# T as four quarter-array products on TensorE, with x copied in three batches an iteration

## The edit

A 128x128 weight that was block-diagonal over the two samples is replaced by four 64x64 products, one for each pair of row half r and column half e of the array. A quarter with r = e reads the sample's x from xbd; one with r != e reads xsw, a new copy of x with the two samples' halves exchanged. The results go to two banks by row half (ps_t2), so that a_sb and a_tab are half as large, and sample 1 has its heads in the other order, which the weights wv, wres and perm_id follow. T moves behind the AV product in TensorE's order. x is brought to xbd and xsw in three batches an iteration (chunks 0 and 1, 2 and 3, 4) of four transfers each, where each chunk had two; the first batch is issued at the end of the iteration before. ps_xt shrinks from two banks to one, and x is turned and copied to xt in three lumps in step u = 3, instead of two lumps in steps 3 and 4.

```diff
-XT_LUMPS = [(0, 5), (5, 5)]
+XT_LUMPS = [(0, 4), (4, 3), (7, 3)]
 BK_LUMPS = [(0, 3), (3, 3), (6, 4)]
+X_LOADS = [(0, 2), (2, 4), (4, 5)]
+X_LOAD_OF = [0, 0, 1, 1, 2]
 BUF3 = [0, 1, 2, 0, 1]
 AGO3 = [2, 2, 5, 3, 3]
 NB3 = [2, 2, 1]
...
-        ps_t, ps_s, ps_pt, ps_v, ps_y, ps_bk = (
+        ps_s, ps_pt, ps_v, ps_y, ps_bk, ps_xt = (
             ctx.enter_context(nc.psum_tensor(n, [P, 512], F32))
-            for n in ("ps_t", "ps_s", "ps_pt", "ps_v", "ps_y", "ps_bk"))
-        ps_xt = ctx.enter_context(nc.psum_tensor("ps_xt", [P, 2, 512], F32))
-
-        a_banks = [(ps_xt[:, 0, :], ps_xt[:, 1, :]), (ps_y, ps_bk)]
+            for n in ("ps_s", "ps_pt", "ps_v", "ps_y", "ps_bk", "ps_xt"))
+        ps_t2 = ctx.enter_context(nc.psum_tensor("ps_t2", [P, 2, 512], F32))
+        ps_t = ps_t2[:, 0, :]
+
+        a_banks = [(ps_t2[:, 1, :], ps_xt), (ps_y, ps_bk)]
...
-        a_tab = sb("a_tab", [P, D, H, 2, E])
         xbd = sb("xbd", [P, U, PC, 2, F])
-        a_sb = sb("a_sb", [P, U, H, 2, E])
+        xsw = sb("xsw", [P, U, PC, F])
+        a_sb = sb("a_sb", [P, U, H, E])
...
         a_in = [sem(f"a_in{b}") for b in range(U)]
-        xbd_in = [sem(f"xbd_in{b}") for b in range(U)]
+        xb_in = [sem(f"xb_in{g}") for g in range(len(X_LOADS))]
...
             for s in range(2):
-                sp.dma_start(wv[s * E:(s + 1) * E, :], w_v).then_inc(S["wvr_in"], 16)
-                for h in range(H):
-                    c0 = h * E + s * HD
+                for r in range(H):
+                    h = r ^ s
+                    c0 = r * E + s * HD
+                    sp.dma_start(wv[s * E:(s + 1) * E, r * HD:(r + 1) * HD],
+                                 w_v[:, h * HD:(h + 1) * HD]).then_inc(S["wvr_in"], 16)
                     sp.dma_start(wres[s * E:(s + 1) * E, c0:c0 + HD],
                                  w_res[:, h * HD:(h + 1) * HD]).then_inc(S["wvr_in"], 16)
...
+            def load_x(t, g):
+
+                lo, hi = X_LOADS[g]
+                p0 = chunk(t, lo) % (U * ITS * 2) * PC
+                for s in range(2):
+                    mine, other = slice(s * E, (s + 1) * E), slice((1 - s) * E, (2 - s) * E)
+                    px = bass.ds(p0, (hi - lo) * PC)
+                    sp.dma_start(xbd[mine, lo:hi, :, s, :].rearrange("p u q j -> p (u q) j"), xt[mine, px, :]
+                                 ).then_inc(xb_in[g], 16)
+                    sp.dma_start(xsw[mine, lo:hi, :, :].rearrange("p u q j -> p (u q) j"), xt[other, px, :]
+                                 ).then_inc(xb_in[g], 16)
+
             def body(t, on):
                 for u in range(U):
                     if "front" in on:
...
                         c = chunk(t, u)
                         ge(sp, S["t_mm"], c - 4)
                         d = sp.value_load(gdom[0:1, bass.ds(c, 1)], min_val=0, max_val=D - 1)
-                        sp.dma_start(a_sb[:, u, :, :, :].rearrange("p h s e -> p (h s e)"),
-                                     a_tab[:, bass.ds(d, 1), :, :, :].rearrange("p a h s e -> p (a h s e)")
+                        sp.dma_start(a_sb[:, u, :, :].rearrange("p h e -> p (h e)"),
+                                     a_tab[:, bass.ds(d, 1), :, :].rearrange("p a h e -> p (a h e)")
                                      ).then_inc(a_in[u], 16)
-
-                        if u == 0 and "xt_on" in on:
-                            sp.wait_ge(S["xt_ev"], t * 2)
-                        ge(sp, S["s_mm"], c - 4)
-                        ge(sp, S["v_mm"], c - 4)
-                        for s in range(2):
-                            r = slice(s * E, (s + 1) * E)
-                            sp.dma_start(xbd[r, u, :, s, :], xt[r, pairs(c), :]).then_inc(xbd_in[u], 16)
+                    if "front" in on and u == 1:
+                        ge(sp, S["v_mm"], (t - 5) * U - 1)
+                        load_x(t, 1)
+                    if "front" in on and u == 2:
+                        ge(sp, S["v_mm"], (t - 5) * U)
+                        load_x(t, 2)
                     if u == 0 and "bk" in on:
                         j = t - 11
...
                         sp.wait_ge(S["y_ev"], (j // ITS + 1) * (U * ITS))
                         sp.dma_start(yst[:, :, :], yt[:, bass.ds(j % ITS * FI, FI),
                                                       bass.ds(j // ITS % 2 * NP, NP)]).then_inc(S["y_in"], 16)
-
-            over(sp, {"front": FRONT, "xt_on": (0, NI + 1), "seventh": (6, 7), "bk": BK, "first bk": (11, 12)}, body)
+                    if "ahead" in on and u == 4:
+
+                        if "front" in on:
+                            sp.wait_ge(S["v_mm"], (t - 5) * U + 2)
+                        if "xt_on" in on:
+                            sp.wait_ge(S["xt_ev"], (t + 1) * 3)
+                        load_x(t + 1, 0)
+
+            over(sp, {"ahead": (4, NI + 4), "front": FRONT, "xt_on": (4, NI), "seventh": (6, 7), "bk": BK,
+                      "first bk": (11, 12)}, body)
...
-            nc.gpsimd.memset(wres[:, :], 0.0)
-            link(nc.gpsimd.memset(a_tab[:, :, :, :, :], 0.0))
+            link(nc.gpsimd.memset(wres[:, :], 0.0))
...
-            link(nc.vector.tensor_copy(perm_id[:, :].rearrange("p (s h d) -> p s h d", s=2, h=H),
-                                       ident[:, :].rearrange("p (h s d) -> p s h d", h=H, s=2)))
+            for s in range(2):
+                for h in range(H):
+                    y0 = (h ^ s) * E + s * HD
+                    link(nc.vector.tensor_copy(perm_id[:, s * E + h * HD:s * E + (h + 1) * HD], ident[:, y0:y0 + HD]))
...
-                for s in range(2):
-                    for h in range(H):
-                        r = slice(s * E, (s + 1) * E)
-                        last = nc.scalar.activation(a_tab[r, d, h, s, :], a_banks[d % 2][h][r, 0:E], ACT.Copy)
+                for h in range(H):
+                    last = nc.scalar.activation(a_tab[:, d, h, :], a_banks[d % 2][h][:, 0:E], ACT.Copy)
...
+            def x_out(t, g, on):
+
+                f0, nf = XT_LUMPS[g]
+                act.wait_ge(S["xt_mm"], t * 3 + g + 1)
+                if "lag" in on and g == 0:
+
+                    act.wait_ge(S["rt_mm"], (t - 5) * U)
+                    act.wait_ge(S["t_mm"], (t - 5) * U)
+                    for b in range(len(X_LOADS)):
+                        act.wait_ge(xb_in[b], (t - 5) * 64)
+                nc.scalar.activation(
+                    xt[:, bass.ds(t // ITS % 2 * NP, NP), bass.ds(t % ITS * FI + f0, nf)],
+                    ps_xt[:, 0:nf * NP].rearrange("p (f q) -> p q f", f=nf), ACT.Copy).then_inc(S["xt_ev"], 1)
...
                         nc.scalar.activation(t_sb[:, b, :, :, :],
-                                             ps_t[:, 0:W].rearrange("p (h q i) -> p q h i", h=H, q=PC),
+                                             ps_t2[:, :, 0:HW_].rearrange("p r (q i) -> p q r i", q=PC),
...
-                        ge(act, S["xt_mm"], t * 2)
+                        ge(act, S["xt_mm"], t * 3)
                         nc.scalar.activation(xint[0:NP, :, :, :].rearrange("p f s e -> p s f e"), xin[0:NP, :, :, :],
                                              ACT.Copy).then_inc(S["xc_done"], 1)
-                    if "xt" in on and u >= 3:
-                        f0, nf = XT_LUMPS[u - 3]
-                        act.wait_ge(S["xt_mm"], t * 2 + u - 2)
-                        if "lag" in on and u == 3:
-
-                            act.wait_ge(S["rt_mm"], (t - 5) * U)
-                            act.wait_ge(S["t_mm"], (t - 5) * U)
-                            for b in range(U):
-                                act.wait_ge(xbd_in[b], (t - 5) * 32)
-                        xv = ps_xt[:, :, :].rearrange("p a (f q) -> p q (a f)", f=4)
-                        nc.scalar.activation(
-                            xt[:, bass.ds(t // ITS % 2 * NP, NP), bass.ds(t % ITS * FI + f0, nf)],
-                            xv[:, 0:NP, 0:nf], ACT.Copy).then_inc(S["xt_ev"], 1)
+                    if "xt" in on and u == 3:
+                        x_out(t, 0, on)
+                        x_out(t, 1, on)
                     if lagged(on, u, 3):
                         c, b = chunk(t, u, 3), BUF3[(u - 3) % U]
                         act.wait_ge(S["pt_mm"], c + 1)
...
                                 ps_v[0:TOK, 0:PC * E].rearrange("p (q h d) -> p q h d", q=PC, h=H),
                                 ACT.Copy, scale=vmask[0:TOK, s:s + 1])
                         last.then_inc(S["v_ev"], 1)
+                    if "xt" in on and u == 3:
+                        x_out(t, 2, on)
...
+            def x_turn(t, g):
+                f0, nf = XT_LUMPS[g]
+                ge(pe, S["xt_ev"], t * 3 + g)
+                for f in range(nf):
+                    last = nc.tensor.transpose(ps_xt[:, f * NP:(f + 1) * NP],
+                                               xint[0:NP, f0 + f, :, :].rearrange("p s e -> p (s e)"),
```

(46 more changed lines are left out.)

## The computation

```python
idx = domain_ids - 1
keys = jnp.einsum('bfe,eo->bfo', inputs, W_key)
values = jnp.einsum('bfe,eo->bfo', inputs, W_Value)
querys = jnp.einsum('bfe,beo->bfo', inputs, W_Query_domains[idx])
q, k, v = (a.reshape(b, f, H, HD) for a in (querys, keys, values))
scores = jnp.einsum('bihd,bjhd->bhij', q, k) / np.sqrt(HD)
attn = jax.nn.softmax(scores, axis=-1)
out = jnp.einsum('bhij,bjhd->bihd', attn, v).reshape(b, f, e)
out = jax.nn.relu(out + jnp.einsum('bfe,eo->bfo', inputs, W_Res))
mean = jnp.mean(out, axis=-1, keepdims=True)
var = jnp.mean(jnp.square(out - mean), axis=-1, keepdims=True)
out = (out - mean) * jax.lax.rsqrt(var + EPS) * ln_scale[idx][:, None, :] + ln_bias[idx][:, None, :]
```

## The kernel as it stood

| | us |
|---|---|
| time, median of 3 runs (lowest, highest) | 8633.13 (8631.03, 8640.19) |
| the profiled execution, its own time | 8651.08 |
| its span | 8649.3 |

### Profiler output for the unedited kernel

How to read it: one execution, slowest core, us unless ns; L and a number is a source line. 1 busy time by engine, 2 the same in 40 slices (tenths; PEclk the granted TensorE clock), 3 DMA queues, 4 the chain that set the end, 5 groups by cost and what they waited for, 6 DMA issues and landing times.

```text
span 8649.3 us, 285142 instructions
## 1 busy us (share of the span) xinstructions
PE 8207.7 (95%) x91083; PEld 7232.0 (84%) x91083; DVE 6844.8 (79%) x12202; ACT 5432.7 (63%) x9935; POOL 6995.5 (81%) x6288
## 2 busy tenths in 40 slices
PE   6999999999999999999999999999999999999994
PEld 5888888888888888888888888888888888888883
DVE  6688888888878888788888887878888888888885
ACT  2666666666666666666666666666666666666662
POOL 1588888888888888888888888888888888888886
PEclk8999999999999999999999999999999999999996
DMA  2444444444444444444444444444444444444442
GB/s 47 109 130 129 130 129 128 130 129 130 132 126 132 126 132 129 129 129 129 129 129 130 129 132 127 132 126 133 127 131 129 130 129 129 129 128 130 128 120 67
DMA packets 1899855, 1080.88 MB, mean 125 GB/s; under 512 B 1600560, under 2 KB 1811896, under 8 KB 1899827
## 3 DMA queue, kind: packets, MB, share of 16 engines
q1 hardware_dynamic: 1783667, 639.34, 28.9%
q0 software_dynamic: 116160, 441.18, 17.7%
HBM read 238.21 MB, written 216.28 MB: 53 GB/s over the span
## 4 chain that ended last, share of the span: by engine, by line
POOL 36%; issue 27%; DVE 21%; PE 10%; DVEq 3%; POOLq 2%; DMA 1%; ACT 0%; SPq 0%; ACTq 0%
POOL rstd L386 14%; POOL n_sb L333 6%; DVE n_sb L524 5%; DVE mx L558 5%; POOL o_sb L337 5%; POOL out_y L362 5%; DVE lsum L503 5%; POOL gb_sb L378 4%; PE ps_s L748 4%; PE ps_bk L739 3%; DVE sm L535 2%; DVE c_sb L507 2%; DVEq L524 1%; POOL g_idx L370 1%; DVEq L83 1%
## 5 line engine op out<-in xcount | busy, mean ns | idle before, releaser
L350 POOL TENSOR_TENSOR e_sb<-e_sb,sm 100x500 f32<-100x500 f32 x1650 | 1683.8, 1020 | 756.0 <-DVE sm L538 755.9
L646 ACT ACTIVATE e_sb<-e_sb 100x500 f32<-100x500 f32 x1650 | 1023.2, 620 | 1456.7 <-DVE e_sb L563 1456.6
L706 PE MATMUL ps_t<-xt,a_sb 128*128 (+1 forms) x6600 | 1694.3, 379 | 191.2 <-DMA a_sb<-a_tab 190.3
L748 PE MATMUL ps_s<-xbd,t_sb 128*100 128x100 f32 x16500 | 1783.7, 256 | 0.0
L765 PE MATMUL ps_v<-wv,xbd 128*100 128x64 f32 x16500 | 1682.7, 249 | 0.0
L642 ACT ACTIVATE pt_sb<-ps_pt 100x500 f32<-100x500 f32 x1650 | 969.0, 587 | 1095.1 <-PE ps_pt L758 808.3
L748 PEld LDWEIGHTS ps_s<-xbd,t_sb 128*100 128x100 f32 x16500 | 1610.3, 168 | 37.6
L706 PEld LDWEIGHTS ps_t<-xt,a_sb 128*128 128x128 f32 x6600 | 1229.4, 190 | 436.9 <-issue 304.9
L765 PEld LDWEIGHTS ps_v<-wv,xbd 128*100 128x100 f32 x16500 | 1591.2, 168 | 0.0
L717 PEld LDWEIGHTS ps_y<-pt_sb,vbd 100*64 100x64 f32 x33000 | 1096.6, 137 | 531.4 <-issue 530.7
L650 ACT ACTIVATE vbd<-ps_v,vmask 100x320 f32<-100x320 f32 x3300 | 1532.5, 515 | 2.0 <-PE ps_v L765 2.0
(11 more groups left out here) (99 smaller groups left out, 9738.8 us busy)
## 6 DMA issues: line engine op xcount, KB each, us to landing
a_sb<-a_tab SPq DMA_DIRECT2D x1650, 128.0 KB, 2.1
xbd<-xt SPq DMA_DIRECT2D x3300, 62.5 KB, 2.2
yst<-yt SPq DMA_DIRECT2D x330, 625.0 KB, 4.0
xin<-in_x,x_idx POOLq DMA_INDIRECT x660, 4.1
out_y<-o_sb,o_idx POOLq DMA_INDIRECT x660
gb_sb<-gb_scratch,g_idx POOLq DMA_INDIRECT x330, 3.7
xt<-in_w_q SPq DMA_DIRECT2D x1, 128.0 KB, 3.0
g_tab<-gdom_scratch SPq DMA_DIRECT2D x5, 6.4 KB
```

Of the source, the lines that this page charges most:

```text
L350: nc.gpsimd.tensor_tensor(v, v, r, ALU.mult).then_inc(S["e_norm"], 1)
L706: last = nc.tensor.matmul(ps_t[:, h * HW_:(h + 1) * HW_], a_sb[:, u, h, :, :].rearrange("p s e -> p (s e)"), xt[:, pairs(c), :].rearrange( ...
L748: last = nc.tensor.matmul(ps_s[0:TOK, q * TOK:(q + 1) * TOK], t_sb[:, BUF3[b], q, :, :].rearrange("p h i -> p (h i)"), xbd[:, b, q, :, :]. ...
```

## Measured

Run time went up by 20.3%.

| | before | after |
|---|---|---|
| time, median (lowest, highest), us | 8636.66 (8631.03, 8643.56) | 10390.71 (10388.5, 10392.29) |
| ratio to before, 95% interval | | 1.203 (1.2009 to 1.2051) |
| span of the profiled execution, us | 8649.3 | 10388.5 |
| mean granted clock of TensorE | 0.986 | 0.883 |

The kernel became 20.3% slower, 1754 us, or 5.3 us in each of the 330 iterations. The direction was forecast; the size lies outside the range.

A forecast was written before the change was run, and what follows sets the result against it. TensorE was taken to bound the kernel where the change acts; T's 760 us saving would become idle time, and 1.8 us more per iteration gave 8633 + 590 = 9220 us. Predicted: 9190 us, range 8780 to 9360.

The forecast's parts named there:

- The new wait: First chunk of an iteration: its AV product starts 2.65 us later, held until a_sb, issued behind four x transfers, lands.
- the order of VectorE, GpSimd and ScalarE ahead of that x copy: From lvar to the last x copy on ScalarE: waits that do not shrink with T; copy ends at 4111.3.
- The step that failed: Growth of an iteration's loop: 2.65 us later start less about 0.85 us won back, 1.8 us, 590 us over 330 iterations.
- The gain on the way to the next lvar: VectorE after the first chunk's stall: wins back about 0.85 us before the next lvar by clearing its backlog in the stall.
- the chain of transfers: SyncE after the x copy: four issues at 0.69 us each, 1.1 us to a_sb's issue, landing 2.1 us later.
- the prediction's sum: Whole kernel: 8633 us plus 590 us of longer iterations gives 9220 us.
- T's own gain: T on TensorE, each chunk's step: 0.93 us falls to about 0.47 us, freeing 0.46 us, 760 us over 1650 steps.
- The other side: Last x copy: ScalarE some 3 us earlier, transfers in time, half the saving stays, about 8250 us; chance of faster 0.19.

## Looking back

### Why the prediction was right in direction and too small in size

**The main cause.** The change makes the first chunk of each iteration wait for a chain that used to run beside TensorE: last x copy on ScalarE, four DMA issues, the issue of a_sb (T's weights), its landing. TensorE stands still for 4.12 us an iteration ahead of AV, the product of the probabilities and the values, and then runs its next step at half clock, 6.99 us in place of 4.12 us. The old kernel with the first chunk made to wait for its transfers and an a_sb issued behind them, and T as before, took 10394.0 us, against 10390.7 us for the whole change. That they agree so closely is in part luck, since its gap is shorter (3.00 us) and T is not cheaper in it; but it shows that this wait alone is enough for a loss of 1757 us. The changed kernel with the wait relaxed to the block that is really read took 8911.8 us.

**The new wait was read rightly.** The prediction said that the first chunk would be held back behind the last x copy by a_sb, issued behind four transfers. The trace names a_sb for 1346.4 us of idleness ahead of AV, and issuing a_sb ahead of the transfers shortened the gap from 4.12 to 2.95 us. Also right was that the order of VectorE, GpSimd and ScalarE ahead of that x copy does not shrink with T: from the end of lvar (VectorE's variance, for which GpSimd waits) to the end of the x copy 12.2 us, with 12.1 us to the point where the prediction placed its end.

**The step that failed: a stall was priced as its wait alone.** The prediction let the iteration grow by 1.8 us: 2.65 us of later start, less 0.85 us that VectorE would win back in the gap. It grew by 5.3 us. The missing term is the clock, which the sum put at nothing. The granted clock is 0.50 behind the gap, and with 3.73 us of products that nothing reads laid into the gap, nothing else changed, it stayed at 1.00 and the kernel took 9559.9 us, 831 us less. The gain on the way to the next lvar did come once the clock held: from the start of the first AV to the start of lvar 9.54 us passed before the change and 8.81 us with the added products, 0.73 us less (how much of it is VectorE's backlog and how much the cheaper T is not separated). In the changed kernel the same way took 11.61 us, because at half clock VectorE waited for TensorE.

The sign was in the trace of the kernel before. Its mean clock is 0.986, and the clock is at 1.00 in most iterations, where the gaps are short. But 13 times in it TensorE waits about 2 us for VectorE's c_sb, and behind nine of these gaps the clock falls, as here: the scores (L748) take 1.87 us where they take 1.04 us in the iteration before. The prediction has no term for it.

```profile
4137.67 1.22 PE L739 MATMUL ps_bk<-perm_id,yst 128*125 128x128 f32 x4 [1.95 <-DVE c_sb L507]
4138.68 1.87 PE L748 MATMUL ps_s<-xbd,t_sb 128*100 128x100 f32 x10
```

```profile
4138.00:4141.00 3.00, 3.00 (x18) 3.00 (x18) 1.24 (x4) 1.05 (x2) 2.47 (x2) 0.50 0.51 136
```

The Trainium skill, TensorE: Matmul & The Clock Gate, section "HAM oscillation — how this bites in real kernels", tells of the same pattern: a wait for a DMA that comes round in every turn of a loop is paid a second time, by the clock, in every turn. This trace agrees: 0.883 mean clock after, 0.986 before.

**A smaller term: the chain of transfers.** It was put at 5.95 us from x copy to AV and took 6.76 us: 0.26 us to the first issue, 1.49 in place of 1.1 us from the last x issue to that of a_sb, and 2.27 in place of 2.1 us from there to the start of AV. That is 0.8 us an iteration, 267 us. From the 9220 us of the prediction's sum, 831 us for the clock and 267 us for the transfers lead to 10318 us; of the 73 us that are left, the smaller gain on the way to lvar (0.73 and not 0.85 us) would be 40 us, and the rest is unexplained.

**T's own gain was half of what was said.** Four products at once were to save 0.46 us a step. They do run at once, but from AV to AV an undisturbed step took 4.38 us before and takes 4.12 us after: 0.26 us, 430 us over 1650 steps. T takes 0.58 us and not 0.47 us until the next product starts, and 0.09 us more pass between the residual product and the product behind it, which is now AV.

The Trainium skill, TensorEngine Tiling (Array Packing), section "Key Properties", says that TensorE drains when the tiling mode changes. That would fit both, since AV, T and the scores now stand in three modes one after another; no run here separates it.

**The other side** was that ScalarE would reach the x copy 3 us earlier and the transfers land in time, for 8250 us. It did not: the exponential ahead of the copy still waits 1.64 us for VectorE. Nor would it have brought the 8250 us: where the stall was taken out, iterations took 24.97 us against 25.3 us before, because TensorE then waits 1.39 us for VectorE's c_sb, which hangs on GpSimd's rstd. Of T's 1.3 us an iteration, 0.3 us arrive.

### What to carry to other kernels

When an operand that an engine read directly is replaced by a copy made by DMA, count from the event that the copy waits for to its landing, every issue in the queue's program order included, and see whether the first user has that much slack. Price a new gap on TensorE twice, once as the gap and once for the step behind it at half clock, and look in the trace at hand for gaps of that length and what the clock did behind them. Here the gaps of 2.5 us and more ahead of the first chunk cost the clock all but once, gaps of 1.4 us sometimes. And ask what the wait must protect: here x of the iteration just ended is needed by the next one only once in five iterations, and a wait on the exact block gave back 1479 of 1754 us.

### What the runs showed of the hardware

The clock fell behind shorter gaps than the one of the change, too, and behind the shortest of them not always. Counted over the traces past their first 400 us, behind the new gap ahead of the first chunk it fell in all 316 cases in the changed kernel (4.15 us in the median) and in all 317 in the old kernel with the wait (2.98 us), and in 309 of 310 with a_sb ahead (2.74 us). In the kernel with the relaxed wait, 206 gaps ahead of ps_bk (the slice that is turned back) are 1.3 to 1.5 us long, and it fell behind 37 of them; what decides is not settled here. Two neighbouring iterations have the same gap, 1.39 and 1.40 us, with the same work in the iteration ahead of it: behind the first the clock stayed at 1.00, behind the second these windows show it fall (granted clock after POOL's column).

```profile
4120.00:4122.00 2.00, 1.84 (x19) 1.85 (x20) 1.54 (x5) 1.30 (x3) 0.98 (x2) 1.00 0.75 225
...
4145.00:4147.00 2.00, 1.88 (x12) 1.88 (x13) 1.28 (x4) 1.27 (x3) 1.02 (x2) 0.63 0.73 218
4147.00:4149.00 2.00, 2.00 (x14) 2.00 (x14) 1.28 (x3) 0.48 (x1) 1.85 (x3) 0.52 0.63 199
```

Work that nobody needs, 3.73 us of products of the identity with itself, made the kernel 8% faster than the same kernel without it.
